# A four-layer graph network: second joining, output projection, feed forward, norms and relation products written as one stage of five groups

### Which function is being tuned?

```python
# L1, after the edge attention (out = segment sums of the weighted values):
out = out.reshape(n, D) @ Wo + bo
x = x + alpha * out                                  # here x is the normed input of the layer
xn = _layernorm(x, ln2_g, ln2_b)
ff = jax.nn.gelu(xn @ W1 + b1, approximate=False) @ W2 + b2       # 256 -> 1024 -> 256
x = x + beta * ff
...
x = x + _L1_gnn_ref(h, ...)
h = jnp.maximum(_layernorm(x, axis=-1), 0.0)
# L2, first line:
all_h = jnp.einsum('ni,rio->nro', h, weight)         # eight relations: 256 -> 8 * 256
```

### What does the change do?

`combine`, the reload of `h`, `output_projection`, both `layer_norm`s, `feed_forward` and `project` of this place are replaced by `join_and_forward`. It scales and splits the partial sums in a first block (`split_parts`), in which all weights, `h` and `x` are loaded too. In a second block every engine walks the same fixed list of 25 small stages: per group of five blocks "sums", "join", "out", "forward" and "tables". Gain and offset of the affine norm, alpha and beta are multiplied into weights and biases; biases are added by GpSimd to the rows instead of by products. The relation products leave through six stage buffers of 512 columns instead of two of 2048. The joining of the last layer still uses `combine`. The core of the diff (the helpers of the split take their large tiles from a scope that closes before the second block):

```diff
+def stages_of_forward():
+    yield from (("sums", 0), ("join", 0), ("sums", 1), ("out", 0), ("join", 1), ("sums", 2), ("forward", 0), ("out", 1), ("join", 2),
+                ("sums", 3), ("tables", 0), ("join", 3), ("forward", 1), ("out", 2), ("sums", 4), ("tables", 1), ("join", 4),
+                ("forward", 2), ("out", 3), ("tables", 2), ("forward", 3), ("out", 4), ("tables", 3), ("forward", 4), ("tables", 4))
+def join_and_forward(nc, C, L, label, home, x, rel, x_kept, h_kept, out_w, out_b, alpha_dram, ln, w1, b1, w2, b2, beta_dram, rel_w):
+    ps, O = C.psum, L.order
+    FB = w1.shape[1] // P
+    FH = FB // 2
+    R = rel_w.shape[0]
+    CHUNK = 512
+    CHUNKS = R * DIM // CHUNK
+    TURNED, HIDDEN = 2, 5
+    RESULT = (4, 7)
+    CHUNK_BANK = (7, 5, 6, 4)
+    SLOTS = 6
...
+                pool.wait_ge(vectors_in, 112)
+                pool.wait_ge(weights_in, 48)
+                pool.tensor_scalar(weight_o[:], weight_o[:], alpha[:], None, ALU.mult).then_inc(weights_scaled, 1)
+                pool.tensor_scalar(bias_o[:], bias_o[:], alpha[:], None, ALU.mult).then_inc(weights_scaled, 1)
+                pool.tensor_scalar(bias2[:], bias2[:], beta[:], None, ALU.mult).then_inc(weights_scaled, 1)
+                pool.wait_ge(weights_scaled, 3)
+                add_bias(0)
+                add_bias(1)
+                pool.tensor_scalar(weight2[:], weight2[:], beta[:], None, ALU.mult).then_inc(weights_scaled, 1)
+                pool.wait_ge(offset_done, 1)
+                for k in range(2):
+                    pool.tensor_scalar(weight1[:, k, :], weight1[:, k, :], gain[:, k:k + 1], None, ALU.mult).then_inc(weights_scaled, 1)
+                pool.wait_ge(x_in, 16)
+                for g in range(GROUPS):
+                    pool.tensor_tensor(x[:, group_of(g), :], x[:, group_of(g), :], bias2[:].unsqueeze(1).to_broadcast([P, GROUP, DIM]), ALU.add
+                                       ).then_inc(x_biased, 1)
+                    pool.wait_ge(y_ready, GROUP * g + GROUP)
+                    pool.wait_ge(x_biased, g + 1)
+                    pool.tensor_tensor(x[:, group_of(g), :], x[:, group_of(g), :], y[:, g % 2], ALU.add).then_inc(xy_ready, 1)
+                    if g + 2 < GROUPS:
+                        add_bias(g + 2)
...
+                def banks_free():
+                    pe.wait_ge(y_ready, count["out"])
+                    pe.wait_ge(x_ready, count["forward"])
+                    pe.wait_ge(staged, CHUNKS * count["tables"])
...
+                def hide(b, t):
+                    pe.wait_ge(turned_copied, t + 1)
+                    for f in range(FB):
+                        if f % FH == 0 and b % GROUP:
+                            pe.wait_ge(hidden_ready, FB * (b - 1) + f + FH)
+                        for k in range(2):
+                            last = pe.matmul(ps[:, HIDDEN + f // FH, P * (f % FH):P * (f % FH) + P], weight1[:, k, f * P:f * P + P],
+                                             turned_t[:, t % 3, k, :], start=(k == 0), stop=(k == 1))
+                        if f % FH == FH - 1:
+                            last.then_inc(hidden_mult, 1)
...
+                def chunks(b, t):
+                    pe.wait_ge(turned_copied, t + 1)
+                    for c in range(CHUNKS):
+                        if count["tables"]:
+                            pe.wait_ge(staged, CHUNKS * (b - 1) + c + 1)
+                        for k in range(2):
+                            last = pe.matmul(ps[:, CHUNK_BANK[c], :], turned_t[:, t % 3, k, :], weight_r[:, k, CHUNK * c:CHUNK * c + CHUNK],
+                                             start=(k == 0), stop=(k == 1))
+                        last.then_inc(chunk_done, 1)
...
+                for stage_name, g in stages_of_forward():
+                    first, last_block = GROUP * g, GROUP * g + GROUP - 1
+                    if stage_name == "sums":
+                        for b in members(g):
+                            sum_block(pe, C, L, S, b)
+                    elif stage_name == "out":
+                        if g == 0:
+                            pe.wait_ge(vectors_in, 112)
+                            pe.wait_ge(weights_in, 48)
+                            for f in range(FB):
+                                for k in range(2):
+                                    last = pe.matmul(ps[:, RESULT[0], f:f + 1], weight1[:, k, f * P:f * P + P], offset[:, k:k + 1],
+                                                     start=(k == 0), stop=(k == 1))
+                            last.then_inc(offset_done, 1)
+                            pe.wait_ge(bias_ready, 1)
+                            pe.wait_ge(weights_scaled, 3)
+                        t = turn_out(first)
+                        banks_free()
+                        for b in members(g):
+                            ahead = turn_out(b + 1) if b < last_block else None
+                            multiply_out(b, t)
+                            t = ahead
+                    elif stage_name == "forward":
+                        if g == 0:
+                            pe.wait_ge(weights_scaled, 6)
+                        t = turn_forward(first)
+                        ahead = turn_forward(first + 1)
+                        banks_free()
+                        hide(first, t)
+                        for b in members(g):
+                            if b < last_block:
+                                hide(b + 1, ahead)
+                            if b + 1 < last_block:
+                                ahead = turn_forward(b + 2)
+                            second(b)
+                    elif stage_name == "tables":
+                        if g == 0:
+                            pe.wait_ge(relations_in, 16 * R)
+                        t = turn_tables(first)
+                        banks_free()
+                        for b in members(g):
+                            ahead = turn_tables(b + 1) if b < last_block else None
+                            chunks(b, t)
+                            t = ahead
...
+                for stage_name, g in stages_of_forward():
+                    first, last_block = GROUP * g, GROUP * g + GROUP - 1
+                    if stage_name == "sums":
+                        for b in members(g):
+                            move_block(act, C, L, S, b)
+                    elif stage_name == "join":
+                        group_exponentials(act, S, g)
+                    elif stage_name == "out":
+                        for b in members(g):
+                            copy_turned(out_done, b + 1)
+                        if g:
+                            norm_x(first - GROUP)
+                            norm_x(first - GROUP + 1)
+                        if g < 3:
+                            roots(act, M1, g)
+                    elif stage_name == "forward":
+                        if g == 0:
+                            act.wait_ge(bias_ready, 1)
+                            norm_y(first)
+                            norm_y(first + 1)
+                        copy_turned(hidden_mult, 2 * first + 2)
+                        copy_turned(hidden_mult, 2 * first + 4)
+                        norm_y(first + 2)
+                        for b in members(g):
+                            gelus(b)
+                            if b + 1 < last_block:
+                                copy_turned(hidden_mult, 2 * b + 6)
+                            if b + 2 < last_block:
+                                norm_y(b + 3)
+                        roots(act, M2, g)
+                        if g == GROUPS - 1:
+                            norm_x(first)
+                            norm_x(first + 1)
+                    elif stage_name == "tables":
+                        copy_turned(chunk_done, CHUNKS * first + CHUNKS)
+                        for b in members(g):
+                            if b < last_block:
+                                copy_turned(chunk_done, CHUNKS * b + 2 * CHUNKS)
+                            if b + 1 < last_block:
+                                norm_x(b + 2)
+                            evacuate(b)
+                            if b == first and 3 <= g + 1 < GROUPS:
+                                roots(act, M1, g + 1)
+                            if b == first + 1 and g + 1 < GROUPS:
+                                norm_y(GROUP * (g + 1))
+                                norm_y(GROUP * (g + 1) + 1)
...
+                for stage_name, g in stages_of_forward():
+                    if stage_name == "sums" and g + 1 < GROUPS:
+                        for b in members(g + 1):
+                            pick_block(dve, C, O, S, b)
+                    elif stage_name == "join":
+                        group_maxima(dve, L, S, home, g)
+                        group_scales(dve, L, S, home, O.has_edges, g)
+                        group_join(dve, L, S, home, g, joined_rows)
+                    elif stage_name == "out":
```

(107 more changed lines are left out.)

471 lines of the change are left out of this document (108 added, 363 removed).

### Where does the old version spend its time?

One profiled execution on the slowest core, in us unless ns is written; L12 is line 12 of the kernel. 1 busy time (PEld: TensorE's weight loads), 2 busy tenths in 40 slices (PEclk: granted clock), 3 DMA queues, 4 the chain that ended last, 5 costly groups with the idle time before them and its releaser, 6 DMA issues. The chain is left out here.

```text
span 8521.4 us, 145500 instructions
## 1 busy us (share of the span) xinstructions
PE 6280.4 (74%) x33974; PEld 4675.6 (55%) x33975; DVE 5148.5 (60%) x14789; ACT 3761.7 (44%) x11211; POOL 5154.7 (60%) x5137
## 2 busy tenths in 40 slices
PE   7767666666669989977988989567755556677675
PEld 6656555555546666654666666455433334445444
DVE  6777776666657777776988889521122223455556
ACT  3322222333347667643777777123100001677772
POOL 0477776777767767732767667000377774777772
PEclk9876777777789999988999999789877787788887
DMA  7411111111145555533666666101444443444442
GB/s 219 138 16 17 17 17 26 33 33 33 34 101 140 139 135 138 141 84 111 188 177 175 183 178 184 44 11 58 125 107 107 107 107 79 106 107 108 108 107 47
DMA packets 1014939, 849.97 MB, mean 100 GB/s; under 512 B 752318, under 2 KB 841965, under 8 KB 1011003
## 3 DMA queue, kind: packets, MB, share of 16 engines
q0 software_dynamic: 258592, 652.19, 27.8%
q1 hardware_dynamic: 710037, 147.81, 8.9%
q10 hardware_dynamic: 45780, 44.08, 1.5%
HBM read 723.02 MB, written 120.67 MB: 99 GB/s over the span
## 5 line engine op out<-in xcount | busy, mean ns | idle before, releaser
L1128 POOL DMA_INDIRECT edges_kv<-kv,edges_rec x1712 | 1869.2, 1092 | 810.4 <-issue 536.2
L1238 PE MATMUL banks<-edges_kv,edges_hot 128*128 128x288 f32 (+2 forms) x5136 | 1516.4, 444 | 321.6 <-DVE edges_kv L1512 270.1
L1669 POOL DMA_INDIRECT edges_rows<-rel,edges_rec x856 | 821.0, 959 | 966.7 <-DMA edges_rec<-by_dst_records 717.6
L1238 PEld LDWEIGHTS banks<-edges_kv,edges_hot 128*128 128x128 f32 x5136 | 1039.5, 212 | 643.5 <-issue 314.5
L551 POOL DMA_INDIRECT by_src_records<-sort_by_src_rec,sort_pos_i x808 | 783.9, 970 | 525.5 <-issue 510.9
L1128 POOL DMA_INDIRECT edges_kv<-feat,edges_rec x856 | 841.6, 983 | 269.8 <-issue 253.3
L1685 PE MATMUL banks<-edges_rows,edges_hot 128*128 128x256 f32 x1712 | 628.8, 531 | 474.2 <-DMA edges_rows<-rel,edges_rec 451.6
L551 POOL DMA_INDIRECT by_dst_records<-sort_by_dst_rec,sort_pos_i x808 | 783.6, 970 | 280.1 <-issue 238.6
L681 PE MATMUL banks<-sort_table,sort_hot_hi_t 128*128 128x128 f32 x3232 | 736.9, 366 | 267.9 <-DVE sort_junk L622 267.8
L1685 PEld LDWEIGHTS banks<-edges_rows,edges_hot 128*128 128x128 f32 x1712 | 430.1, 263 | 672.9 <-issue 411.4
L1356 ACT ACTIVATE edges_off<-columns,edges_column 128x128 bf16<-128x128 f32 x2568 | 784.7, 390 | 0.0
(11 more groups left out here) (446 smaller groups left out, 13187.7 us busy)
## 6 DMA issues: line engine op xcount, KB each, us to landing
edges_kv<-kv,edges_rec POOLq DMA_INDIRECT x1712
sort_feat<-in_edge_attr_dram SPq DMA_DIRECT2D x100, 256.0 KB, 3.5
rel<-tables_stage SPq DMA_DIRECT2D x25, 1008.0 KB
by_dst_records<-by_dst_blank ACTq DMA_DIRECT2D x1, 17120.0 KB, 54.4
edges_rec<-by_dst_records SPq DMA_DIRECT2D x107, 160.0 KB
edges_rows<-rel,edges_rec POOLq DMA_INDIRECT x856
edges_kv<-feat,edges_rec POOLq DMA_INDIRECT x856
by_src_records<-sort_by_src_rec,sort_pos_i POOLq DMA_INDIRECT x808, 2.1
```

Source lines behind the costliest of these rows:

```text
L1128: pool.indirect_dma_start(kv[:, r, c, 0:koff + DIM], None, tab, bass.IndirectOffsetOnAxis(ap=reci[:, r, c, idx:idx + 1], axis=0)).then_inc ...
L1238: last = pe.matmul(ps[:, 6 + m % 2, 0:OW], hot[:, b % 2, c, :], kv[:, b % BUFS, c, koff:koff + OW], start=(c % 2 == 0), stop=(kind != 1 an ...
L1669: pool.indirect_dma_start(rows[:, b, c, :], None, tab, bass.IndirectOffsetOnAxis(ap=reci[:, b, c, idx:idx + 1], axis=0)).then_inc(gathered ...
```

### How fast was the old version?

| what | value |
|---|---|
| median of 3 runs | 8524.43 us (8517.27 to 8533.97) |
| the profiled execution | 8523.12 us, span 8521.4 us, mean granted TensorE clock 0.847 |
| TensorE matmul busy | 6280.4 us, 74% of the span |
| VectorE busy | 5148.5 us, 60% |
| ScalarE busy | 3761.7 us, 44% |
| GpSimd busy | 5154.7 us, 60% |

### Did it help?

New time over old: 0.9776, so faster.

The changed kernel took 8326.68 us (median of 8 runs, 8320.93 to 8345.56) against 8520.85 us of the kernel before (8 runs, 8508.70 to 8533.97): a ratio of 0.9776, 95% interval 0.9765 to 0.9786, or 194.2 us less.

The account below looks back on a forecast made before the run. TensorE, with idle holes, was taken to bound this part: 477 us busy + 27 splitting + 16 barrier and gathers + 50 holes = 570 instead of 716 us, 146 less, 8 given back; forecast 8386 us, range 8345 to 8440.

Parts of the forecast that it names:

- the holes that the small stages would leave: Borders of small stages: some 5 us after each of five forward stages, twenty others 1 to 1.5 us, together 50 us.
- the products' busy time: TensorE in the changed stretch: about 477 us, with transposes about 20 us, output products 24 us and no bias products.
- the 8 us given back on top: Part of the 146 us gain, given back for stretches below full clock and slower stores in 512-column pieces.
- the holes at the borders of phases: Old stretch: TensorE idle 196 us, at phase borders with weight loads behind barriers and whole norms, all on the path.
- The second norm's chain behind a forward stage: After each of five forward stages, statistics, root and ScalarE's copy must pass before TensorE goes on: some 5 us each.
- The other borders: The twenty small-stage borders not behind a forward stage: 1 to 1.5 us each.
- splitting, barrier and first gathers: Splitting of parts in front, about 27 us; barrier and first gathers behind the stretch, about 16 us.
- removing the bias products: In the changed stretch the bias products vanish from TensorE's busy time; no separate size given.
- The rival: Small stages: each drains 8 us more, clock falls to half; 25 x 8 us, about 8580 us; slower had chance 0.03.
- the sum: The stretch's terms: 477 + 27 + 16 + 50 = 570 us in place of 716, 146 us less.

### Why the prediction had the direction right and the size wrong

The main cause of the 194.2 us: the old kernel let TensorE stand still between its phases, while both norms ran over all rows and weights were loaded behind barriers, 101.3 us at the three borders; the new one has other products there and spends 7.9 us between them. TensorE's idle time fell by 130.7 us (195.6 to 64.9 us), its busy time by 49.4 us, which together are the 180.1 us that the stretch lost (713.7 to 533.6 us). Cut at the first and last product of each kind on TensorE, the parts are, in us (the middle kernel is the new stage in four blocks behind barriers, each with its loads behind its barrier; the time between the kinds holds 7.0 us of products for the norm's offset there and 3.6 us in the changed kernel):

| part | old kernel | four blocks, late loads | changed kernel |
|---|---|---|---|
| splitting of the parts | 26.9 | 29.0 | 29.0 |
| sums of parts | 69.3 | 64.0 | 68.0 |
| output products | 88.0 | 58.0 | 37.3 |
| feed forward | 231.9 | 199.8 | 196.1 |
| relation products | 180.3 | 182.5 | 181.3 |
| between these kinds | 101.3 | 51.6 | 7.9 |
| behind the last product | 16.0 | 14.1 | 14.0 |

So 93.4 us come from the borders, 50.7 us from the output products and 35.8 us from the feed forward. In the latter two 35 us are waits inside the loops, for VectorE's copy of the rows and ScalarE's copy of the turned ones; they went with the new loop, which turns rows a block ahead and without a copy by VectorE. The rest is busy time: 28.8 us in the output products and their transposes, which run at or near full clock now, and 22.5 us in the feed forward, of which the bias products are 9.6 us (so much busy time it lost when they alone were left out).

The prediction, 8386 us with 8345 to 8440 us as its range, named the idle borders and forecast 138 us; the measured 8326.68 us lie below the range. The step that failed is the size it gave to the holes that the small stages would leave, 50 us where 24.4 us were measured; the products' busy time (477 us, measured 466.1 us) and the 8 us given back on top erred the same way.

- **That the holes at the borders of phases carry the gain: right for about half of it.** With both norms left out, the old kernel took 8456.3 instead of 8514.2 us, 58 us less, and its borders shrank by 54.3 us; the other 47.0 us of the borders are barriers, loads and first rows. In the new stage, sorted by kind, three barriers added 10.2 us to the stretch, and loads behind them 17.7 us more (27.1 us at the borders, less what splitting and sums gained). A further 50.5 us of the old idle time lay not at borders but inside output projection and feed forward.
- **That the small stages would leave 50 us of holes: wrong, they leave 24.4 us.** Of the 64.9 idle us, 26.5 us lie in the splitting of the parts and 14.0 us behind the last relation product. The second norm's chain behind a forward stage was put at 5 us; where an out stage follows, 2.2 us pass with the transposes in it, and behind the last forward stage 4.1 us. The five aggregations take 0.45 us together, and the table load lies in ScalarE's idle time. The other borders were put at 1 to 1.5 us each, and several have no wait; 8.8 us of the 24.4 us are waits inside the forward stages.
- **That the products take 477 us: 11 us too many.** TensorE was busy for 466.1 us behind the splitting. Busy times of groups had been added, though short transposes overlap the products beside them: 0.38 us of a transpose in the timeline, 0.22 us until the next product begins. In the changed kernel the same addition gives 487.3 us, 21.2 us above the measured busy time. The forecast came within 11 us because it also left out or underrated 15.3 us: transposes 28.9 us instead of 20, output products 26.8 instead of 24, and 3.6 us of products for the norm's offset.
- **That splitting, barrier and first gathers take 43 us: right**, 29.0 and 14.0 us.
- **That a few us had to be given back for slow clock and for stores in smaller pieces: wrong**, 8 us. What slow clock there was (0.95 on the mean, 26.8 instead of 24 us for the output products) lies within the 466.1 us, and the relation products run at 7.1 us a block, as before.
- **That removing the bias products saves their busy time: wrong as a single step.** Without them the old kernel took 8522.9 us against 8514.2. The gain came with the whole loop: 9.2 us a block before, 7.25 us in the middle of a new stage, and 35.8 us over all 25 blocks, since each of the five stages has waits at its start and end.
- **The rival, that every engine waits in line for the slowest and the clock falls, 25 x 8 us in all: it does not happen in the mixed order, but such waits are real.** With all five stages of a group before those of the next, the kernel took 8414.6 us (stretch 625.4 us, clock 0.89); with all groups' stages of one kind before the next kind 8362.1 us (571.0 us, 0.92), beside 8513.5 us for the old kernel. Mixing the groups is worth up to 37 us against the better of the two; 6.2 us of them are a wait beside GpSimd's bias additions, which that kernel makes during the first joining.
- **Outside the stretch: 14 us that the sum did not have.** About 8 us are in the relation sums behind it, 1086.4 us from first to last product before and 1078.1 us after. The rest is no more than single executions differ by (8508.7 to 8534.0 us for the old kernel).

So the missed 56 us (194.2 instead of 138 us) are 34 us in the stretch (180.1 instead of 146 us: 25.6 us of holes and 10.9 us of busy time, less 2.3 us of relation sums that the 716 us held), 8 us given back for nothing and 14 us outside. The range was too narrow at its low end, since holes, products and the part given back all erred to the careful side.

By steps, the stretch goes from 713.7 us to 598.9 (four blocks with late loads, but norms by group, rows turned ahead, no bias products), to 581.2 (loads early), to 571.0 (no barriers between the kinds), to 533.6 us (groups mixed). By the table, the first step's 114.8 us are 49.7 us at the borders, 30.0 us in the output products and 32.2 us in the feed forward; what each edit in it (norms by group, rows turned ahead, biases off TensorE) gives by itself was not tried apart, save for the norms and the bias products in the old kernel.

### What carries over to other kernels?

When phases over all rows follow each other, the passes between them that leave TensorE without work can cost as much as all barriers and loads around them (here 54 us for two norms, 47 us for the rest of the borders), and waits inside the loops come on top (50 us): price each by its own wait in front of TensorE. Merging phases is only the first half; put another group's products where a chain of VectorE and ScalarE runs, and turn rows a block ahead. Do not add up busy times of groups for a tight forecast, and do not count an instruction's removal as a gain before looking at what it stands in for.

### What was unexpected in the hardware?

**VectorE held up by GpSimd.** In the kernel that finishes one group before the next, VectorE needs 4.17 us for one of the joining's multiplications that takes 1.49 us elsewhere, and 2.83 us for a count of 128x5 values that takes 0.16 us elsewhere. The count ends as GpSimd's instruction ends, the multiplication 1.35 us after one does (timeline of VectorE and GpSimd):

```profile
5397.45 5.44 POOL L2589 TENSOR_SCALAR tables_weight<-tables_weight,tables_beta 128x2048 f32<-128x2048 f32 x1
...
5400.09 2.83 DVE L2046 TENSOR_SCALAR tables_count<-tables_far 128x5 f32<-128x5 f32 x1 [10.04 <-ACT tables_far L2022]
...
5408.88 2.96 POOL L2595 TENSOR_TENSOR x<-x,tables_bias 128x1280 f32<-128x1280 f32 x1
5409.02 4.17 DVE L2087 TENSOR_TENSOR tables_far<-tables_far,tables_dens 128x1280 f32<-128x1280 f32 x1
```

GpSimd ends at 5402.89 and 5411.84 us. VectorE's count ends at 5402.92 us, its multiplication at 5413.19 us, as if its 1.49 us had begun when GpSimd was done. The Trainium skill, page "SBUF — State Buffer", section "SBUF: two separate sides", says that GpSimd and VectorE share one pair of ports as an exclusive lock, which VectorE takes in a two-port mode or, against a GpSimd instruction that reads SBUF, with two SBUF inputs. The multiplication, with two such inputs, agrees with it; the count has one, and whether it ran in a two-port mode no row shows. Not all rows agree: while GpSimd scaled weights for 5.72 us from 5403.19 us on, most of VectorE's two-input instructions took their usual 0.20 us, and two took 1.00 and 0.89 us. In the changed kernel the cost is small: the variance step of the first norm takes 0.88 us on the mean instead of 0.17 us, five times. In the kernel sorted by kind it reached TensorE, as a wait of 6.2 us.

**Gathers with two durations.** The 856 gathers of the relation sums are the same instructions in all kernels; before and in the changed kernel (min/median/max ns, first and last start):

```profile
L1669 POOL DMA_INDIRECT edges_rows<-rel,edges_rec x856: 956/960/970, 6073.0 to 7153.5; - x172
```

```profile
L1669 POOL DMA_INDIRECT edges_rows<-rel,edges_rec x856: 945/949/1017, 5891.6 to 6963.4; - x172
```

All three kernels with the old stages show medians of 957 or 960 ns, all five with the joined stage 946 to 949 ns, and the relation sums are 6 to 9 us longer in the first three. What in the old stages does it stays open; it wasn't tried apart.
